# Prefix products ahead of the attention; part of the routing's norms, scaling, logits and gates inside it

### What does this kernel compute?

```python
h = _L0_tok_ref(x, ...)                      # gated 3x3 token layer
h = jnp.concatenate([h, txt], axis=1)
h = h + _L0_attn_ref(_layernorm(h), W_Q, W_V, W_O)
h = h + _L0_ffn_ref(_layernorm(h), gate_w, gate_b, W1, b1, W2, b2)

# attention: the mask leaves each token itself (near) and piecewise constant scores (far), so
# y[t] = sum over whole segments + share * (sum of the earlier tokens of t's own segment) + own share * v[t]

# ffn (8 experts, top 2 by the gate)
probs = softmax(xf @ gate_w + gate_b)
top2_vals, top2_idx = top_k(probs, 2)
cw = zeros((N, E)).at[arange(N)[:, None], top2_idx].add(top2_vals)
for e in range(E):
    acc += cw[:, e:e+1] * (gelu(xf @ W1[e] + b1[e]) @ W2[e] + b2[e])
```

### Which lines change?

- The prefix products of all 29 tiles are made before the attention, in pairs, into banks 0 to 2; ScalarE copies them to SBUF (`pre_sum`), 15 copies of 112 x 512 (the last of 256) placed before, between and behind the square root and the exponential of the shares.
- In the attention GpSimd multiplies the tile's prefix product by its share (`near_part`) and makes `self_part` in one operation. TensorE adds both by identity products in the same bank, and VectorE adds that bank to `h` in one operation.
- The second norm is made in five groups of tiles (4, 7, 7, 6, 5), four of them inside the attention. GpSimd scales tiles 0 to 23 (21 of them inside the attention loop), VectorE the last five. TensorE's transposes and logits follow one and two iterations behind the scaling.
- The gates of group 0 are inside the attention, with the first two steps of group 1; eight steps of group 1 come after it, and the last eight during the first block of the experts.

```diff
@@ -51,6 +51,10 @@
 CWB = [[0], [1, 2, 3], [4, 5, 6, 7]]
 GROUPS = [(0, 4), (4, 16), (16, 29)]
 GATE_LATE = 3
+GATE_TAIL = 10
+LN_GROUPS = [(0, 4), (4, 11), (11, 18), (18, 24), (24, 29)]
+BY_POOL = 24
+PRE_PAIRS = (29 + 1) // 2
...
+def scale_plan():
+
+    at, free = {}, 0
+    for a, b in LN_GROUPS[:-1]:
+        free = max(free, b + 3)
+        for u in range(a, b):
+            at[u] = free
+            free += 1
+    return at
+
+
+SCALE_IT = scale_plan()
+SCALED = {i: u for u, i in SCALE_IT.items()}
+TURNED = {i + 1: u for u, i in SCALE_IT.items()}
+LOGIT = {i + 2: u for u, i in SCALE_IT.items()}
+FIRST_GATE = SCALE_IT[GROUPS[0][1] - 1] + 3
+SECOND_GATE = SCALE_IT[GROUPS[1][1] - 1] + 3
+SHARES_IT = FIRST_GATE + 11
+
+
 def gate_plan():
 
-    places = [(m, e) for m in range(5) for e in (1, 3, 7)]
+    places = [(0, 5), (0, 6), (0, 7)] + [(m, e) for m in range(1, 5) for e in (1, 3, 7)]
...
                 sp.dma_start(b2_last[half * 16:half * 16 + 16, :], by_half[0, half, 0:4, :, 0:256]).then_inc(s["d_ffn2"], 16)
+            weights_down(0)
             sp.wait_ge(s["y_h"], TT)
-            weights_down(0)
             for w in range(2 * NM):
-                if w == 2:
+                if w == 3:
...
+            def prefix_sums(n):
+
+                if n >= 3:
+                    pe.wait_ge(s["f_pre"], n - 2)
+                for j in range(2 * n, min(2 * n + 2, TT)):
+                    at = (1 + SPLIT.index(j) if j in SPLIT else 0) * TP
+                    mm = pe.matmul(ps[0:TP, n % 3, j % 2 * 256:j % 2 * 256 + 256], tab("prefix", TP + 1)[:, at:at + TP],
+                                   unit(vals[0:TP + 1, :], j), start=True, stop=True)
+                mm.then_inc(s["f_pps"], 1)
...
+            pe.wait_ge(s["d_carry"], 16)
+            for n in range(PRE_PAIRS):
+                prefix_sums(n)
             pe.wait_ge(s["f_vsb"], 2)
             pe.wait_ge(s["g_lo"], 2)
-            pe.wait_ge(s["d_carry"], 16)
+            pe.wait_ge(s["f_pre"], PRE_PAIRS)
...
                 if live(i):
                     wait(pe, "y_h", i - 1)
-                    v = unit(vals[0:TP + 1, :], i)
-                    at = (1 + SPLIT.index(i) if i in SPLIT else 0) * TP
-                    pe.matmul(ps[0:TP, 2 + p, 0:256], tab("prefix", TP + 1)[:, at:at + TP], v, start=True, stop=True)
                     wait(pe, "y_dwt", i + 1)
                     pe.matmul(ps[0:TP, 4 + p, 0:256], dwT[p], vseg, start=True, stop=False)
-                    wait(pe, "y_self2", i + 1)
+                    wait(pe, "y_near", i + 1)
+                    pe.matmul(ps[0:TP, 4 + p, 0:256], ident[0:TP, 0:TP], near_part[p], start=False, stop=False)
+                    wait(pe, "y_self", i + 1)
                     pe.matmul(ps[0:TP, 4 + p, 0:256], ident[0:TP, 0:TP], self_part[p], start=False, stop=True).then_inc(s["y_ps"], 1)
+                if i in LOGIT:
+                    logits(LOGIT[i])
+                if i in TURNED:
+                    if i == SHARES_IT + 1:
+                        pe.wait_ge(s["g_cwt"], 1)
+                    transposes(TURNED[i])
+                if i == SHARES_IT:
+                    turn_weights(0, 2 + (TURNED[i] + 1) % 2)
...
+            ahead = max(u for i, u in TURNED.items() if i < TT + 2) + 1
+            for u in range(ahead, NU):
+                logits(u - 1)
+                transposes(u)
+            logits(NU - 1)
...
-            pe.wait_ge(s["y_h"], TT)
-            transposes(0)
-            transposes(1)
-            for u in range(NU):
-                logits(u)
-                if u + 2 < NU:
-                    transposes(u + 2)
-                if u == 13:
-                    turn_weights(0)
             pe.wait_ge(s["g_cwt"], 1)
             for k in range(0, E * NM + LAG, 2):
                 m, e = k // E, k % E
                 if m < NM:
                     up_product(m, e)
                     up_product(m, e + 1)
-                if k == 0:
-                    turn_weights(1)
+                if k == 6:
+                    turn_weights(1, 7)
...
+            def keep_sums(n):
+
+                act.wait_ge(s["f_pps"], n + 1)
+                at, w = n * 512, min(2, TT - 2 * n) * 256
+                act.activation(pre_sum[:, at:at + w], ps[0:TP, n % 3, 0:w], ACT.Copy).then_inc(s["f_pre"], 1)
+
+            for n in range(3):
+                keep_sums(n)
             act.wait_ge(s["f_pow"], 1)
             act.activation(std, var_a, ACT.Sqrt).then_inc(s["f_pow"], 1)
+            for n in range(3, 8):
+                keep_sums(n)
             act.wait_ge(s["f_exp"], 1)
             act.activation(share_w, share_w, ACT.Exp).then_inc(s["f_exp"], 1)
+            for n in range(8, PRE_PAIRS):
+                keep_sums(n)
...
+                if i in TURNED:
+                    copy_x(TURNED[i])
+                if i == SHARES_IT:
+                    weights_turned(0, 2 + (TURNED[i] + 1) % 2)
+                for k, (_, end) in enumerate(LN_GROUPS):
+                    if i == end + 1:
+                        tile_root(k)
+                if i == FIRST_GATE + 1:
+                    gate_exp(0)
+
+            act.wait_ge(s["d_ebias"], 32)
             pipeline(act, attend, TT, 2, 2)
-
-            act.wait_ge(s["ln2"], 5)
-            act.activation(rstd, vare, ACT.Sqrt).then_inc(s["ln2_root"], 1)
-
...
+            ahead = max(u for i, u in TURNED.items() if i < TT + 2) + 1
+            for u in range(ahead, ahead + 2):
+                copy_x(u)
+            gate_exp(1)
+            for u in range(ahead + 2, NU):
+                copy_x(u)
+            gate_exp(2)
+            act.activation(tiny, sm("two_i")[:, 0:1], ACT.Gelu)
...
+            def scale(u):
+
+                pool.wait_ge(s["ln2"], 10 * sum(u >= a for a, _ in LN_GROUPS))
+                if u >= XB:
+                    pool.wait_ge(s["g_tps"], u - XB + 1)
+                pool.tensor_tensor(grid(xn[u % XB], C), unit(h[0:TP, :], u), spread(rstd[:, u * UT:(u + 1) * UT], C), ALU.mult)\
+                    .then_inc(s["g_xn"], 1)
+
             def attend(i, p, live):
                 if live(i):
                     wait(pool, "y_ps", i - 1)
+                    wait(pool, "f_pre", i // 2 + 1)
+                    pool.tensor_tensor(grid(near_part[p], C), grid(pre_sum[:, i * B * C:(i + 1) * B * C], C),
+                                       spread(w_of[:, i, :, NF], C), ALU.mult).then_inc(s["y_near"], 1)
                     pool.tensor_tensor(grid(self_part[p], C), unit(vals[0:TP, :], i),
                                        spread(w_of[:, i, :, NF + 1], C), ALU.mult).then_inc(s["y_self"], 1)
-                    wait(pool, "y_self", i + 1)
-                    pool.tensor_tensor(grid(self_part[p], C), grid(self_part[p], C), unit(h[0:TP, :], i), ALU.add)\
-                        .then_inc(s["y_self2"], 1)
+                if i in SCALED:
+                    scale(SCALED[i])
 
             pipeline(pool, attend, TT, 2, 2)
+            for u in range(max(u for i, u in SCALED.items() if i < TT + 2) + 1, BY_POOL):
+                scale(u)
...
-            def attend(i, p, live):
-
-
-                q = 1 - p
-
-                def stats(half):
-                    if live(i - 1):
-                        m = i - 1
-                        if half == 0:
-                            wait(dve, "y_h", m + 1)
-                        for b in (2 * half, 2 * half + 1):
-                            ins = dve.bn_stats(unit(bn, m, 6)[:, b], unit(h[0:TP, :], m)[:, b])
-                        if half == 1:
-                            ins.then_inc(s["y_bn"], 1)
-
-                if live(i):
-                    wait(dve, "y_ps", i + 1)
-                    dve.tensor_tensor(grid(far_part[p], C), grid(ps[0:TP, 2 + p, 0:256], C),
-                                      spread(w_of[:, i, :, NF], C), ALU.mult).then_inc(s["y_far"], 1)
-                stats(0)
-                if live(i):
-                    wait(dve, "y_far", i + 1)
-                    dve.tensor_tensor(h[0:TP, i * B * C:(i + 1) * B * C], far_part[p], ps[0:TP, 4 + p, 0:256], ALU.add)\
-                       .then_inc(s["y_h"], 1)
-                stats(1)
-
-            pipeline(dve, attend, TT, 2, 2)
-            dve.wait_ge(s["y_bn"], TT)
-            variances(dve, "ln2", 0, bn.rearrange("p (t c) -> p t c", c=6), vare, rstd)
-            inverse_roots(dve, "ln2", 0, vare, rstd, tmp_n, 1)
+            def tile_stats(m):
+
+                dve.wait_ge(s["y_h"], m + 1)
+                for b in range(B):
+                    ins = dve.bn_stats(unit(bn, m, 6)[:, b], unit(h[0:TP, :], m)[:, b])
+                ins.then_inc(s["y_bn"], 1)
+
+            def tile_variances(k):
+
+                a, b = (u * UT for u in LN_GROUPS[k])
+                dve.wait_ge(s["y_bn"], LN_GROUPS[k][1])
+                variances(dve, "ln2", 10 * k, bn.rearrange("p (t c) -> p t c", c=6)[:, a:b], vare[:, a:b], rstd[:, a:b])
+
+            def tile_roots(k):
+
```

(191 more changed lines are left out.)

### Where does the old version spend its time?

The page is one execution under the profiler, slowest core; times in us unless marked ns, Lnnn a source line. Parts: engine busy times, 40 slices in busy tenths (PEclk is TensorE's granted clock), DMA queues, the critical chain, the costliest instruction groups (busy, mean ns, idle before and its releaser), DMA issues.

```text
span 606.4 us, 9402 instructions
## 1 busy us (share of the span) xinstructions
PE 537.3 (89%) x3276; PEld 302.8 (50%) x3276; DVE 459.6 (76%) x1145; ACT 342.1 (56%) x770; POOL 56.4 (9%) x98
## 2 busy tenths in 40 slices
PE   4999999999999966888259957889999999999997
PEld 1455555555455542335136647854555554555554
DVE  2666777758988889976669966878888777777774
ACT  1544444457777774971223323357676777666674
POOL 0000000000000000451049910000000000000000
PEclk9999999999999987888569975559999999999999
DMA  8432522222220001100010000607877788677772
GB/s 206 117 98 84 190 72 72 71 72 72 72 67 6 1 2 33 58 0 6 0 37 1 1 0 2 247 23 274 301 295 273 282 318 297 270 270 291 299 248 84
DMA packets 30594, 77.46 MB, mean 128 GB/s; under 512 B 18371, under 2 KB 22272, under 8 KB 26816
## 3 DMA queue, kind: packets, MB, share of 16 engines
q1 hardware_dynamic: 28899, 75.42, 35.9%
q10 hardware_dynamic: 1648, 1.45, 1.0%
HBM read 73.12 MB, written 3.74 MB: 127 GB/s over the span
## 4 chain that ended last, share of the span: by engine, by line
PE 69%; DVE 16%; POOL 6%; ACT 3%; issue 2%; SPq 1%; DMA 1%; POOLq 0%; DVEq 0%; ACTq 0%
PE ps L992 16%; PE ps L981 14%; PE ps L668 8%; PE ps L713 8%; PE ps L702 6%; POOL work L1318 3%; POOL work L1315 3%; PE ps L742 2%; DVE stack_f L1516 2%; PE ps L959 2%; PE ps L1011 2%; PE ps L866 1%; PE ps L1004 1%; PE ps L950 1%; DVE work L1386 1%
## 5 line engine op out<-in xcount | busy, mean ns | idle before, releaser
L1257 ACT ACTIVATE vx<-ps,bias 128x448 f32<-128x448 f32 (+1 forms) x240 | 129.9, 623 | 58.9 <-PE ps L981 58.9
L1883 DVE TENSOR_TENSOR vx<-vx 128x448 f32<-128x448 f32 (+1 forms) x240 | 131.8, 605 | 39.6 <-ACT vx L1257 35.2
L992 PE MATMUL ps<-vx 128*64 128x448 f32 (+1 forms) x480 | 101.4, 543 | 0.2
L981 PE MATMUL ps<-stack,wts 64*128 64x448 f32 (+1 forms) x720 | 99.1, 382 | 1.9 <-ACT vx L1257 1.9
L1061 ACT ACTIVATE work<-ps,bias 128x448 f32<-128x448 f32 x140 | 78.2, 638 | 37.9 <-PE ps L702 37.9
L1386 DVE TENSOR_TENSOR work<-work,vx 128x448 f32<-128x448 f32 x140 | 79.9, 614 | 18.6 <-ACT work L1061 18.6
L981 PEld LDWEIGHTS ps<-stack,wts 64*128 64x128 f32 x720 | 69.9, 188 | 37.9 <-ACT vx L1257 22.5
L668 PE MATMUL ps<-vx,wts_f 128*64 128x448 f32 x280 | 59.6, 562 | 7.6 <-DMA vx<-in_pair_dram 7.6
L713 PE MATMUL ps<-work,w_sb 128*64 128x448 f32 x280 | 58.8, 549 | 0.0
L992 PEld LDWEIGHTS ps<-vx 128*64 128x64 f32 x480 | 29.2, 137 | 45.8 <-issue 42.4
L702 PE MATMUL ps<-vxr,workr 64*128 64x448 f32 x210 | 46.4, 388 | 0.0
(11 more groups left out here) (243 smaller groups left out, 805.3 us busy)
## 6 DMA issues: line engine op xcount, KB each, us to landing
vx<-cw_rows SPq DMA_DIRECT2D x28, 1792.0 KB, 6.6
vx<-in_pair_dram SPq DMA_DIRECT2D x27, 291.0 KB, 3.2
vx<-in_pair_dram SPq DMA_DIRECT2D x54, 116.0 KB, 3.5
out_dram<-h SPq DMA_DIRECT2D x28, 112.0 KB
vx<-cw_rows SPq DMA_DIRECT2D x2, 896.0 KB, 4.5
work<-in_table_dram SPq DMA_DIRECT2D x1, 1780.0 KB, 9.3
work<-in_table_dram SPq DMA_DIRECT2D x1, 839.0 KB, 5.0
cw_rows<-stack_f SPq DMA_DIRECT2D x7, 56.0 KB, 1.6
```

The costliest lines, as they stand in the source:

```text
L981: mm = pe.matmul(ps[:, e % 2 * 2 + side, 0:n], w[rows, e * HID:(e + 1) * HID], x[m % 2][rows, 0:n], start=(step == 0), stop=(step == 2))
L992: mm = pe.matmul(ps[side * C:(side + 1) * C, 4 + m % 2, 0:units_of(m) * TU], ew2_sb[:, e * C:(e + 1) * C], act_of(m, e, side), start=(e == ...
L1257: act.activation(act_of(m, e, side), ps[:, e % 2 * 2 + side, 0:units_of(m) * TU], ACT.Gelu, bias=eb1_sb[:, e:e + 1])\
L1883: dve.tensor_tensor(g3d, g3d, shares[:, :, side, e % 4], ALU.mult).then_inc(s["e_gm"], 1)
```

### What were the times without the change?

| what | value |
|---|---|
| time, median of 3 runs | 609.31 us (606.47 to 610.45) |
| profiled execution, its own time | 608.17 us |
| its span in the profile | 606.4 us |
| busy over the span | PE 89%, DVE 76%, ACT 56%, POOL 9% |
| shares of the attention made | to 309.7 us |
| attention, 29 tiles | 309.7 to 352.9 us |
| routing, to the first Gelu of the experts | 352.9 to 401.5 us |
| experts and the last stores | 401.5 to 606.4 us |
| attention, one tile: GpSimd's two operations | 0.59 and 0.73 us |
| attention, one tile: VectorE's multiply and its add | 0.42 and 0.40 us |

### Faster or slower?

The kernel now needs 1.9% more time.

The changed kernel takes 620.71 us (median of 4 runs, 619.49 to 621.81) against 609.59 us for the kernel before (606.47 to 610.45): ratio 1.0191, 95% interval 1.0149 to 1.0233. It is 11.1 us slower, where 14 us faster was forecast, and lies above the range of 585 to 604 us. The profiled execution has a span of 617.6 us, against 606.4 us.

What follows compares the result with a forecast made beforehand. The prediction took GpSimd to set the attention's pace. Gaining 29 us behind the attention and losing 11 in it, 2 ahead and 2 in the first expert block gave 14 us saved: 595 us, between 585 and 604.

Steps and rivals of the forecast that it cites:

- The attention, forecast 54 us: Attention loop: grows from 43 to about 54 us, 11 us lost, with GpSimd at 52 us and VectorE at 45 to 50.
- GpSimd's pace (52 us): Attention: two GpSimd operations a tile and a third in 21 iterations, 29 x 1.31 + 21 x 0.66 = 52 us.
- Behind the attention, forecast 20 us: Between attention and experts: 20 us of routing remain instead of 48.6 us, including five scalings paced by TensorE; 29 us gained.
- Ahead of the attention, forecast 2 us lost: Share chain before the attention: ScalarE's later prefix copies may hold the exponential and the last cast; 2 us lost.
- The gates in the first expert block, forecast 2 us: First expert block: the last eight gate steps (4.7 us) fall where VectorE has little room; 2 us lost.
- The prefix part: Attention: with prefix products made beforehand, GpSimd does two operations a tile, counted as 29 x 1.31 us.
- The strongest way to the other side: Attention: waits between four engines add up, 0.9 us more per scaling iteration, 30 us growth, kernel 614 us; chance of slower 0.06.

Runs made afterwards that it cites:

- the prefix part alone: Against the kernel before: only the prefix products moved ahead of the attention; norms, scaling, logits and gates stay behind it; 605.05 us, ratio 0.9917.

### Why was the prediction wrong?

The main cause of the slowdown is the norms made inside the attention. Their waits pause TensorE for 0.7 to 2.4 us at a time, its granted clock then falls to half, and at half clock TensorE is the slowest engine of the attention: a tile with a part of the routing takes 3.15 us, where at full clock it takes 1.63 us of TensorE. The attention grew from 43.4 to 73.7 us.

- **The attention, forecast 54 us, measured 73.7 us. This is the step that failed.** The forecast added up GpSimd's operations (52 us) and VectorE's (45 to 50 us) and took a little more than the larger. It had noted that TensorE was nearly as full as GpSimd, 4.78 of 5.00 us at full clock, but made no sum for TensorE, and took the clock as given. Nor did it ask which copies stand behind a wait for the norms in the programs of ScalarE and GpSimd. The changed kernel's mean granted clock over the attention is 0.66, against 0.94 before.
- **Shown:** with 68 spare products, whose results nobody reads, on TensorE across the norm groups, and nothing taken away, the clock stayed at 1.0 from 322 us to the end of the attention, and the kernel took 606.4 us in place of 620.7. With the variances and roots of the first four groups left out, the attention took 48.8 us and the kernel 594.7 us. So the forecast of GpSimd's pace (52 us) was sound at full clock.
- **How much is clock and how much is waiting** is only bounded. The spare products alone gave 14.3 us back, though they took 14.9 us themselves, so the clock costs at least that much. Taking the norms out gave 26.0 us back (one run), both together with the work of VectorE and ScalarE that went with them. A run with the pauses in place and the clock held up for nothing can't be made.
- **Behind the attention, forecast 20 us, measured 26.4 us.** The forecast counted five units there, 4 us in all; twelve units' logits were left when tile 28 was done. Besides, the change puts the logits of one unit ahead of the transposes of the next, so the copy between them is waited for each time, 1.83 us a unit against 1.04 before. With that order turned round alone, for the last nine units, this stretch took 20.4 us and the kernel 614.3 us.
- **Ahead of the attention, forecast 2 us lost, measured 1.7.** The size was right, the way only in part. The exponential's operand was ready at 301.31 us. A copy of prefix products held ScalarE until 301.45 us, and then a table load of 1.28 us came, which before had been made 5 us ahead of the exponential (at 296.04 us). The last cast was not held.
- **The gates in the first expert block, forecast 2 us: not confirmed.** The stretch of the experts grew by 1.3 us, but by 0.9 us too in the kernel with the prefix part alone (205.8 us), which has no such gates.
- **The prefix part** was right: 29 tiles of two GpSimd operations were forecast at 38 us, and with that part alone the attention takes 37.4 us in place of 43.4, and the kernel 605.05 us against 609.93.
- **The strongest way to the other side** had the size (the attention 30 us longer, 614 us in all) but not the mechanism. It spoke of waits between four engines adding up, 0.9 us in each of 21 iterations, with a chance of 0.06; that its size came out is luck. The pauses of TensorE are 7.3 us in all; most of the rest is what they do to the clock. With the low clock in sight that chance should have been far higher: before the change, TensorE already worked at 0.50 from 361 to 401.5 us, through the routing behind the attention.

With both edits, the spare products and the order turned round, the kernel takes 600.3 us, 20.4 us under the changed one. What is left to 595 us lies in the attention, 60.7 us against 54 forecast. The spare products are a likely part of it, but no run separates them.

### What carries over to other kernels?

When work moves into a stage where TensorE is nearly full, make the sum for TensorE at both clock levels, and look for every wait that can pause it. A chain of small operations on another engine, which is harmless behind the stage, becomes such a pause when the next tile's operands stand behind it in program order. If half clock would make TensorE the slowest engine, pauses cost more than their length: here 7.3 us of them stood in a loss of 26.0 us. Keep TensorE busy across the wait, which gave 14.3 us here, and watch the granted clock in the windows. To put the waiting operation some tiles later is another way, which was not tried.

### What did the hardware show that was not expected?

**The clock did not come back while TensorE was full.** Between 333 and 342 us of the changed kernel it was busy for 9.00 of 9.00 us, and between 372 and 382 us for 10.00 of 10.00, both at 0.50, with transposes and logits between the larger products. It came back near 350.8 us. In the 9 us ahead of that, TensorE ran attention tiles with only one pair of transposes (349.33 us) between them and one pause of 0.90 us, all at 0.50. The same transposes and logits do not pull a high clock down: without the norms, TensorE ran them at 1.00 between 340 and 350 us, 10.00 of 10.00 busy. The Trainium skill, "TensorE: Matmul & The Clock Gate", section "What's actually happening", says that throttled is the default state and that activity releases it. These stretches show that a full TensorE in the profile is not always enough; what is enough no run here separates.

**Small VectorE operations took about three times as long beside GpSimd.** A variance step on 112 x 16 or 112 x 28 values takes 0.52 to 0.55 us while GpSimd is at work, and 0.17 to 0.21 us while it is idle (timeline of the changed kernel, the second and third step, L654 and L655, of the first and the second group):

```profile
321.83 0.54 DVE L654 TENSOR_TENSOR stat<-stat 112x16 f32<-112x16 f32 x1
...
322.41 0.53 DVE L655 TENSOR_TENSOR stat<-stat 112x16 f32<-112x16 f32 x1
```

```profile
339.56 0.21 DVE L654 TENSOR_TENSOR stat<-stat 112x28 f32<-112x28 f32 x1
...
339.80 0.19 DVE L655 TENSOR_TENSOR stat<-stat 112x28 f32<-112x28 f32 x1
```

GpSimd was in its products from 321.71 to 322.91 us, and idle from 339.45 to 341.40 us. The two slow steps end at 322.37 and 322.94 us, within 0.05 us of the ends of GpSimd's two products (322.33 and 322.91 us). So the variances of a group, which ScalarE's root waits for, take 1.2 us in the second group and 2.1 and 2.5 us in the first and the third, where GpSimd was at work beside them. The Trainium skill, "GPSIMD Engine Reference", section "Specifications", says that GpSimd shares its SBUF interfaces with VectorE, and that VectorE instructions with two SBUF inputs or in a two-port mode contend there. The trace agrees for the steps shown, which have two inputs. The last step (L657) has one and also took 0.54 us beside GpSimd at 358.08 us, against 0.17 to 0.18 us; whether it ran in a two-port mode no view shows. The add into `h`, which takes one of its inputs from PSUM, takes 0.42 us in both cases.
